# A graph network kernel: node stages as a written-out two-group pipeline, and a score stage with one operand in PSUM

## What was changed

`node_phase` is rewritten. It goes over seven groups (six of four tiles and one of one) in straight-line code, with two sets of buffers. VectorE, ScalarE and TensorE each do parts of the next group between parts of this one. TensorE reads `kept_agg` itself, VectorE writes `kept_x` itself, so the copies `raw`, `hs` (layer 2), the copy into `xs` (layers 1 and 4) and the copy to `kept_x` are gone. The degree roots are made in layer 0 alone and kept. In the score stage the first VectorE step reads `z` in PSUM for one operand and ScalarE's copy for the other, the attention weights are read from a copy in PSUM, and TensorE waits for that first step, no longer for the copy, before it writes `z` anew. The diff, cut to its core (of the rewritten parts the new lines alone):

```diff
             def score(i, h, b):
                 g = number(i, h, b)
                 v.wait_ge(copied, g + 1)
-                v.scalar_tensor_tensor(lk[:, b], lk[:, b], SLOPE, lk[:, b], ALU.mult, ALU.max).then_inc(leaky, 1)
+                v.scalar_tensor_tensor(lk[:, b], z[b][:, :, :], SLOPE, lk[:, b], ALU.mult, ALU.max).then_inc(leaky, 1)
                 v.wait_ge(leaky, g + 1)
-                v.tensor_tensor(lk[:, b], lk[:, b], bc(k["par"][:, ATT, :], [P, G, D], 1), ALU.mult).then_inc(weighed, 1)
+                v.tensor_tensor(lk[:, b], lk[:, b], bc(att[:, 0:D], [P, G, D], 1), ALU.mult).then_inc(weighed, 1)
...
+            v.tensor_copy(att[:, 0:D], k["par"][:, ATT, :]).then_inc(atted, 1)
...
-                past(pe, copied, g - 1)
+                past(pe, leaky, g - 1)
...
+class Norm:
+    def __init__(self, s, k, name):
+        self.k = k
+        self.stats, self.mv = s.sb(f"{name}_stats", [P, 2, NG, 6]), s.sb(f"{name}_mv", [P, 2, NG, 2])
+        self.sd, self.rs = s.sb(f"{name}_sd", [P, 2, NG]), s.sb(f"{name}_rs", [P, 2, NG])
+        self.have_stats, self.have_mv, self.have_sd, self.have_rs, self.normed = (
+            s.sem(f"{name}_{x}") for x in ("have_stats", "have_mv", "have_sd", "have_rs", "normed"))
+    def moments(self, v, i, x, nb):
+        p = i % 2
+        past(v, self.normed, i - 1)
+        for u in range(nb):
+            w = v.bn_stats(self.stats[:, p, u, :], x[:, u, :])
+        w.then_inc(self.have_stats, 1)
+        v.wait_ge(self.have_stats, i + 1)
+        hold(v)
+        for u in range(nb):
+            w = v.bn_aggr(self.mv[:, p, u, :], self.stats[:, p, u, :])
+        w.then_inc(self.have_mv, 1)
+    def root(self, act, i, nb):
+        p = i % 2
+        act.wait_ge(self.have_mv, i + 1)
+        act.activation(self.sd[:, p, 0:nb], self.mv[:, p, 0:nb, 1], ACT.Sqrt, bias=self.k["eps"][:, 0:1]).then_inc(self.have_sd, 1)
+    def apply(self, v, i, x, out, nb):
+        p = i % 2
+        v.wait_ge(self.have_sd, i + 1)
+        v.reciprocal(self.rs[:, p, 0:nb], self.sd[:, p, 0:nb]).then_inc(self.have_rs, 1)
+        v.wait_ge(self.have_rs, i + 1)
+        for u in range(nb):
+            w = v.tensor_scalar(out[:, u, :], x[:, u, :], self.mv[:, p, u, 0:1], self.rs[:, p, u:u + 1], ALU.subtract, ALU.mult)
+        w.then_inc(self.normed, 1)
...
+        tiles = [(t, min(NG, NT - t)) for t in range(0, NT, NG)]
+        n = len(tiles)
+        xs, hs, a, y, tab, rest, at = (s.sb(x, [P, 2, NG, D]) for x in ("xs", "hs", "a", "y", "tab", "rest", "at"))
+        ff = s.sb("ff", [P, 2, 2, NG, D]) if layer == 0 else None
+        back = [s.ps(f"back{q}", [P, NG, D]) for q in range(2)] if layer == 0 else None
+        fp = [s.ps(f"fp{f}", [P, NG, D]) for f in range(2)] if layer == 0 else None
+        mm = [s.ps(f"mm{q}", [P, NG, D]) for q in range(2)]
+        mm2 = [s.ps(f"mm2{q}", [P, NG, D]) for q in range(2)] if layer == 2 else None
+        tp = s.ps("tp", [P, NG, D]) if layer in (0, 2) else None
+        deg = s.sb("deg", [P, 2, NT]) if layer == 0 else None
...
+            def enter(i):
+                t, nb = tiles[i]
+                p, u = i % 2, slice(0, nb)
+                x_i, h_i = k["x"][:, t:t + nb, :], k["h"][:, t:t + nb, :]
+                if layer in (0, 2):
+                    past(v, got_x, i - 1)
+                if layer == 0:
+                    past(v, rooted_in, 2 * (i - 1))
+                    v.tensor_tensor(hs[:, p, u], h_i, row(BIAS, nb), ALU.add).then_inc(fresh, 1)
+                    v.tensor_tensor(xs[:, p, u], x_i, row(L0_B2, nb), ALU.add).then_inc(rooted_in, 1)
+                    v.wait_ge(turned_back, i + 1)
+                    v.wait_ge(fresh, 2 * i + 1)
+                    v.tensor_tensor(hs[:, p, u], hs[:, p, u], back[p][:, u, :], ALU.add).then_inc(fresh, 1)
+                    v.wait_ge(fresh, 2 * i + 2)
+                    first.moments(v, i, hs[:, p], nb)
+                elif layer == 2:
+                    v.tensor_tensor(a[:, p, u], row(L2_B2, nb), col(WEIGHT_SUM, t, nb), ALU.mult)
+                    v.tensor_tensor(xs[:, p, u], x_i, row(L2_B1, nb), ALU.add).then_inc(fresh, 1)
+                    v.wait_ge(fresh, 2 * i + 1)
+                    v.tensor_tensor(xs[:, p, u], xs[:, p, u], a[:, p, u], ALU.add).then_inc(fresh, 1)
+            def inner(i):
+                t, nb = tiles[i]
+                p, u = i % 2, slice(0, nb)
+                past(v, turned, i - 1)
+                first.apply(v, i, hs[:, p], a[:, p], nb)
+                v.wait_ge(rooted_in, 2 * i + 1)
+                v.tensor_tensor(xs[:, p, u], xs[:, p, u], hs[:, p, u], ALU.add).then_inc(rooted_in, 1)
+                v.wait_ge(first.normed, i + 1)
+                v.tensor_tensor(a[:, p, u], a[:, p, u], row(LN2_G, nb), ALU.mult).then_inc(scaled, 1)
+                v.wait_ge(scaled, i + 1)
+                v.tensor_tensor(a[:, p, u], a[:, p, u], row(LN2_B, nb), ALU.add).then_inc(ready, 1)
+            def take(i):
+                t, nb = tiles[i]
+                p, u = i % 2, slice(0, nb)
+                x_i = k["x"][:, t:t + nb, :]
+                if layer in (1, 2):
+                    past(v, relued, i - 1)
+                if table or cuts or layer == 4:
+                    past(v, tabled, i - 1)
+                v.wait_ge(product, i + 1)
+                if layer == 0:
+                    v.wait_ge(rooted_in, 2 * i + 2)
+                    v.tensor_tensor(x_i, mm[p][:, u, :], xs[:, p, u], ALU.add).then_inc(got_x, 1)
+                elif layer == 1:
+                    v.tensor_tensor(y[:, p, u], mm[p][:, u, :], col(DST_ROOT, t, nb), ALU.mult).then_inc(part, 1)
+                    v.wait_ge(part, i + 1)
+                    v.scalar_tensor_tensor(x_i, y[:, p, u], 0.0, x_i, ALU.max, ALU.add).then_inc(got_x, 1)
+                elif layer == 2:
+                    v.tensor_tensor(y[:, p, u], mm[p][:, u, :], col(WEIGHT_SUM, t, nb), ALU.mult).then_inc(part, 1)
+                    v.wait_ge(fresh, 2 * i + 2)
+                    v.tensor_tensor(xs[:, p, u], mm2[p][:, u, :], xs[:, p, u], ALU.add).then_inc(part, 1)
+                    v.wait_ge(part, 2 * i + 2)
+                    v.tensor_tensor(x_i, xs[:, p, u], y[:, p, u], ALU.add).then_inc(got_x, 1)
+                else:
+                    v.tensor_tensor(y[:, p, u], mm[p][:, u, :], col(DST_ROOT, t, nb), ALU.mult).then_inc(part, 1)
+                    v.wait_ge(part, i + 1)
+                    v.tensor_tensor(y[:, p, u], y[:, p, u], row(L3_B1 if layer == 3 else L3_B2, nb), ALU.add).then_inc(whole, 1)
+                if normed_next:
+                    v.wait_ge(got_x, i + 1)
+                    second.moments(v, i, x_i, nb)
+            def leave(i):
+                t, nb = tiles[i]
+                p, u = i % 2, slice(0, nb)
+                x_i = k["x"][:, t:t + nb, :]
+                if normed_next:
+                    past(v, relued, i - 1)
+                    second.apply(v, i, x_i, y[:, p], nb)
+                    v.wait_ge(second.normed, i + 1)
+                else:
+                    v.wait_ge(whole, i + 1)
+                if table or layer == 4:
+                    past(v, stored[p], i // 2 * 16)
+                if cuts:
+                    past(v, left_over, i - 1)
+                if cuts:
+                    v.scalar_tensor_tensor(tab[:, p, u], y[:, p, u], 0.0, col(SRC_ROOT, t, nb), ALU.max, ALU.mult).then_inc(tabled, 1)
+                elif layer == 4:
+                    v.scalar_tensor_tensor(tab[:, p, u], y[:, p, u], 0.0, x_i, ALU.max, ALU.add).then_inc(tabled, 1)
+                elif table:
+                    v.tensor_scalar(tab[:, p, u], y[:, p, u], 0.0, None, ALU.max).then_inc(tabled, 1)
...
+            if layer == 0:
+                for c, name in enumerate(("deg_dst", "deg_src")):
+                    w = v.tensor_scalar(deg[:, c, :], k[name][:, :], 1.0, None, ALU.max)
+                w.then_inc(degree, 1)
+                v.reciprocal(k["cols"][:, WEIGHT_SUM, :], k["weight_src"][:, :])
+                v.wait_ge(rooted, 1)
+                v.reciprocal(k["cols"][:, 0:2, :], deg[:, :, :])
+                enter(0)
+                inner(0)
+                for i in range(n):
+                    if i + 1 < n:
+                        enter(i + 1)
+                    take(i)
+                    if i + 1 < n:
+                        inner(i + 1)
+                    leave(i)
+            else:
+                enter(0)
+                take(0)
+                for i in range(n + 2):
+                    if i + 1 < n:
+                        enter(i + 1)
+                        take(i + 1)
+                    if i < n:
+                        leave(i)
+                    if cuts and 0 <= i - 1 < n:
+                        cut(i - 1)
+                    if cuts and 0 <= i - 2 < n:
+                        cut_again(i - 2)
...
+            def turn(i):
+                t, nb = tiles[i]
+                act.wait_ge(turned, i + 1)
```

(205 more changed lines are left out.)

107 lines of the change are left out of this document (8 added, 99 removed).

## The computation

```python
h = relu(layernorm(x))
# layer 0: attention; score of an edge, in 8 heads of 16
m = leaky_relu(x_l[src] + x_r[dst] + e, 0.2)
alpha = einsum('ehc,hc->eh', m, att)
...                                   # softmax over dst, sums over edges -> agg
h0 = h + agg + bias                   # nodes0
x = x + h0 + gelu(ln(h0) @ W1 + b1) @ W2 + b2
h = relu(layernorm(x))
...                                   # relation sums -> agg
h1 = agg * deg_isqrt                  # nodes1
x = x + relu(h1 + h1 @ loop_weight)
h = relu(layernorm(x))
...                                   # weighted sums -> agg
x = x + (h @ W1.T + b1) + (agg @ W2.T + b2) / wsum    # nodes2
h = relu(layernorm(x)) * out_norm
...                                   # sums over edges -> agg
h = relu(agg @ W1 * in_norm + b1) * out_norm          # nodes3
...                                   # sums over edges -> agg
x = x + relu(agg @ W2 * in_norm + b2)                 # nodes4
```

## Where the time went without the edit

| | us |
|---|---|
| time, median of 3 | 3887.72 (3880.48 to 3892.22) |
| profiled execution, its own time | 3875.75 |
| span of its trace | 3873.9 |
| PE busy in the span | 2395.1 (62%) |
| DVE (VectorE) busy | 2512.5 (65%) |
| ACT (ScalarE) busy | 1158.1 (30%) |
| POOL (GpSimd) busy | 1614.7 (42%) |

### Profiler output for the unedited kernel

One profiled execution on the slowest core, in us unless ns is written; L12 is line 12 of the kernel. 1 busy time (PEld: TensorE's weight loads), 2 busy tenths in 40 slices (PEclk: granted clock), 3 DMA queues, 4 the chain that ended last, 5 costly groups with the idle time before them and its releaser, 6 DMA issues. The chain is left out here.

```text
span 3873.9 us, 65733 instructions
## 1 busy us (share of the span) xinstructions
PE 2395.1 (62%) x17241; PEld 1854.6 (48%) x17242; DVE 2512.5 (65%) x7680; ACT 1158.1 (30%) x3456; POOL 1614.7 (42%) x1673
## 2 busy tenths in 40 slices
PE   1333332477777643935986566547777778659498
PEld 1333332355655433833436555536666666535345
DVE  8677777666666668744778777757787775521302
ACT  0666664111111103731006555532222220110100
POOL 0677775277777400000007777726677760000000
PEclk9999999688888766967996666666666668779698
DMA  2100000366665302604761111114445438334142
GB/s 82 43 15 15 14 15 12 83 160 155 154 157 155 99 0 86 196 0 168 303 265 54 52 52 52 52 33 146 147 149 165 147 122 216 86 136 180 74 170 102
DMA packets 421237, 417.44 MB, mean 108 GB/s; under 512 B 99568, under 2 KB 387312, under 8 KB 409488
## 3 DMA queue, kind: packets, MB, share of 16 engines
q1 hardware_dynamic: 311072, 267.76, 21.6%
q0 software_dynamic: 53248, 89.99, 8.3%
q10 hardware_dynamic: 56816, 58.40, 4.3%
HBM read 249.99 MB, written 165.97 MB: 107 GB/s over the span
## 5 line engine op out<-in xcount | busy, mean ns | idle before, releaser
L1790 POOL DMA_INDIRECT rel_rows<-relation,rel_idx x416 | 396.7, 953 | 809.3 <-issue 809.3
L899 POOL DMA_INDIRECT score_rows<-left,score_ends x416 | 413.7, 994 | 262.3 <-issue 120.0
L602 POOL DMA_INDIRECT records<-sort_rec,sort_place x416 | 403.3, 969 | 241.8 <-issue 128.4
L2164 POOL DMA_INDIRECT messages<-spread_msg,spread_to x416 | 398.4, 958 | 245.8 <-DVE spread_msg L2096 133.2
L1247 PE MATMUL conv_acc<-conv_dense,kept_cuts 128*128 128x512 bf16 (+1 forms) x1500 | 314.2, 371 | 39.3 <-DMA conv_dense<-dense 39.3
L1807 PE MATMUL rel_acc<-rel_hot,rel_rows 128*128 128x128 f32 x832 | 177.6, 381 | 195.7 <-issue 118.0
L1189 PE MATMUL spread_counts<-spread_both,spread_lo 128*128 128x100 bf16 x1216 | 252.2, 360 | 51.2 <-DVE spread_both L1174 51.2
L1202 ACT CAST spread_stage<-spread_counts 128x400 bf16<-128x400 f32 x304 | 149.6, 492 | 434.1 <-PE spread_counts L1189 433.3
L480 PE MATMUL sort_got<-sort_base_hi,sort_oht 128*128 128x25 bf16 x416 | 35.8, 182 | 354.8 <-ACT sort_oht L506 354.8
L929 PE MATMUL score_z<-early_web,score_at_sb 128*128 128x512 f32 x208 | 148.1, 801 | 168.6 <-DMA score_rows<-left,score_ends 114.7
L1807 PEld LDWEIGHTS rel_acc<-rel_hot,rel_rows 128*128 128x128 f32 x832 | 153.2, 276 | 203.6 <-issue 138.4
(11 more groups left out here) (439 smaller groups left out, 6292.7 us busy)
## 6 DMA issues: line engine op xcount, KB each, us to landing
relation<-relation_out SPq DMA_DIRECT2D x50, 1280.0 KB
conv_dense<-dense SPq DMA_DIRECT2D x18, 3200.0 KB
dense<-spread_stage ACTq DMA_DIRECT2D x19, 1600.0 KB
avg_rows<-messages SPq DMA_DIRECT2D x52, 516.0 KB
score_win<-right SPq DMA_DIRECT2D x416, 64.0 KB
leftsrc<-score_rows ACTq DMA_DIRECT2D x52, 512.0 KB, 3.3
gat_rows<-leftsrc SPq DMA_DIRECT2D x52, 512.0 KB
spread_win<-table SPq DMA_DIRECT2D x416, 64.0 KB
```

The lines of the kernel that those rows point to most:

```text
L602: pool.indirect_dma_start(out=d["records"][:, :], out_offset=bass.IndirectOffsetOnAxis(ap=place[:, p, u:u + 1], axis=0), in_=rec[:, p, u, ...
L899: pool.indirect_dma_start(out=rows[:, h, u, :], out_offset=None, in_=d["left"][:, :], in_offset=bass.IndirectOffsetOnAxis(ap=ends[:, h, u: ...
L1790: pool.indirect_dma_start(out=rows[:, h, u, :], out_offset=None, in_=d["relation"][:, :], in_offset=bass.IndirectOffsetOnAxis(ap=idx[:, h, ...
L2164: pool.indirect_dma_start(out=d["messages"][:, :], out_offset=bass.IndirectOffsetOnAxis(ap=to[:, h, u:u + 1], axis=0), in_=msg[:, h, u, :] ...
```

## A guess before measuring

VectorE was taken to bound node layers 1 to 4, a serial chain layer 0, and gathers' issue to be near the score stage's pace. Savings 73 + 28 + 6 = 107 us off 3887.7 gave 3781 us, range 3757 to 3808.

## On the chip

The kernel now needs 3.2% less time.

| | before | after |
|---|---|---|
| time, median of 4 (us) | 3884.1 (3879.55 to 3892.22) | 3758.39 (3752.53 to 3759.53) |
| ratio, with its 95% interval | | 0.9681 (0.9666 to 0.9695) |
| span of the trace (us) | 3873.9 | 3756.6 |

The change takes 125.7 us off (3.2%); the prediction was 107 us off, at 3781 us. The measured time lies in the forecast range of 3757 to 3808 us, but only 1.4 us above its lower end: the direction held, the sizes of several terms did not.

The account below looks back on a forecast made before the run.

Parts of the forecast that it names:

- a node stage's saving comes off the end: Node stages run between barriers with nothing beside them, so time saved in one comes off the kernel's end.
- VectorE would bound layers 1 to 4, for 73 us saved: Node stages of layers 1 to 4: about 38, 61, 28 and 20 us, from 60.5, 90.6, 44.5 and 24.4.
- The forecast's terms for layer 1: Layer 1: VectorE 29.4 us, some 3 off, about 1 for seven groups, 7 to 8 for fill and drain; about 38.
- the fill and drain: Node stages: filling the first group and draining the last adds 7 to 8 us (layers 1, 2), 7 (3), 6 (4).
- the engines took turns because every buffer was single: Node stages, 345.8 us together: single buffers make engines take turns; the change lets them overlap.
- the dropped copies were worth some 3 us in a stage: Dropped copies and repeated roots: some 3 us off each of layers 1, 2 and 4, 1 us off layer 3.
- layer 0 would take 98 us in place of 125.8: Layer 0's node stage: 10 + 6 steps and a short tail, about 98 us, 28 us saved.
- a step does take about 14 us: Layer 0's node stage: a step of four tiles should take about 14 us, one group's chain staying serial.
- the score stage would give 6 us: Score stage: gathers' issue on GpSimd is near the pace; an operand in PSUM may lessen VectorE's disturbance, 6 us.
- `z`, freed later, would not bind: Score stage: the later release of `z` should not bind, as there are two.
- The forecast's case for the other side: `z` stalls TensorE over a microsecond in each of 104 score groups, straight-line stages gain nothing: 3900 us; slower had chance 0.01.

## Looking back

### Why the prediction was right, and where it was not

The measured time, 3758.39 us against 3884.1 before (ratio 0.9681, 0.9666 to 0.9695), lies inside the forecast range of 3757 to 3808 us, 1.4 us from its edge. The main cause is that the five node stages, which run between barriers with nothing beside them, went from 358.4 to 257.4 us in the traces; the score stage's gathers gave another 19.1 us. With the node stages alone changed the kernel took 3766.39 us against 3872.34 (106 us off), with the score stage alone 3846.44 us (26 us off). The node stages' gain has two halves. One is the new order in which VectorE and ScalarE take up the next group: put back, the kernel took 54 us more. The other is ScalarE's copy of the sums, which is gone: put back into a kernel without that order, it made the kernel 1.46%, some 57 us, longer.

**That a node stage's saving comes off the end: right.** The barriers make it so, and the relation, spreading and convolution stages between them kept their lengths within some 4 us.

**That VectorE would bound layers 1 to 4, for 73 us saved: the size was nearly right, 79 us** (23.8, 28.8, 21.5 and 5.2). VectorE's busy time in layer 1 is 27.0 of the 34.6 us between its first matmul and its last instruction; the rest is the first product and short waits. The forecast's terms for layer 1 (29.4 us, less 3, with 1 and 7 to 8 added) make 35 us and not the 38 it gave; cut as the forecast cut it, from 2521.0 to 2558.4 us, the stage took 37.4. Layer 3 was mis-sized: 16.5 us were forecast and 21.5 came. VectorE is busy there for 20.0 of 23.6 us, so the fill and drain cost less than the 7 us that were put down.

**That the engines took turns because every buffer was single, and that the dropped copies were worth some 3 us in a stage: wrong in its cause.** This is the step that failed in the reasoning, though the sum hid it. The forecast priced the dropped copies by VectorE's time alone, which did fall by 1.5 to 3 us in layers 1 to 4, and gave ScalarE's copy of the sums no part in the turns. With VectorE and ScalarE put back in order the kernel took 3803.20 us where 3749 would be the change's time on that chip, so the new order is worth 54 us. With TensorE held to one group as well it took the same, 3801.31 us, so without the new order the second set of product buffers is worth next to nothing. What was left came from a copy. With ScalarE's copy of the sums put back into that kernel the five stages grew from 314.9 to 372.7 us, 57.8 us for 35 copies of about 0.6 us, and in layer 1 from 43.5 to 69.3 us; all the two-group buffers were still there. The copy stood in ScalarE's order behind its last piece of the group before, and TensorE could not begin without it. In layer 4, where ScalarE had no such piece, the same copies cost 0.8 us. What the second buffers in SBUF are worth by themselves no run shows; as the code is written, the new order needs them.

The accounts close so. The stages took 358.4 us before. The new code in seven groups in place of five, with this one copy, without the new order and with TensorE held to one group, took 14 us more (372.7). Without the copy they take 314.9, with TensorE free to run ahead 310.0, with the new order of VectorE and ScalarE 257.4 us. The order brings 32 us in layer 0, 9 in layer 2, 11 in layer 3, 2 in layer 1 and nothing in layer 4. These differences hold what TensorE's clock did too, and that share was not separated: over the five stages its matmuls are busy 124.0 us before and 110.5 after, with the mean granted clock between 0.50 and 0.63 before and between 0.63 and 0.67 after.

**That layer 0 would take 98 us in place of 125.8: mis-sized.** In the same bounds it took 104.9. Its chain through two products and the GELU does stay serial, and a step does take about 14 us, but only three of the five whole steps did (14.35, 14.1 and 14.3 us); two took 16.4 and 16.2, which is 4.6 of the 7 us that were missed. In those the last product's matmuls were slow:

```profile
1668.49 3.78 PE L2130 MATMUL nodes_mm<-early_w,nodes_ff 128*128 128x128 f32 x16 [1.36 <-ACT nodes_ff L2048]
...
1684.60 2.02 PE L2130 MATMUL nodes_mm<-early_w,nodes_ff 128*128 128x128 f32 x16 [1.45 <-ACT nodes_ff L2048]
```

The granted clock of the first was 0.50, 1.2 GHz, and around the second 1.00, 2.4 GHz. In the kernel before, the same product (of five tiles there) took 2.50 us in four of its five groups and 4.02 us in one, so the fast rate in every step was not to be expected. Layer 0 saved 21.7 us and not 28.

**That the score stage would give 6 us: mis-sized, 19 us in the traces.** The mechanism was right. The gathers' mean fell from 994 to 949 ns, and 416 times 45 ns is 18.7 us. The forecast went by the median (944 ns both times) and the longest, which don't say how many gathers were held; the mean stood on the profile's page and was 50 ns over the median, 21 us in all. With the weights alone read from PSUM the mean was 959 ns, so most of the gain is that one operand. The section "Who interferes with whom" of the page "SBUF — State Buffer" of the Trainium skill says that a VectorE instruction with two inputs in SBUF contends with a GpSimd instruction that reads SBUF. The trace agrees: a gather that began at 831.06 us under such steps took 1.44 us and ended 0.09 us after VectorE's. The same section tells of a probe in which `tensor_tensor` did not stall DMAs of GpSimd, and infers that it takes nothing that the making of descriptors needs. For these indirect gathers the measurement says otherwise, and it decides: 116 of 416 took over 1.0 us before, 89 of them beside the `tensor_tensor` by the weights, and with one operand of that step moved to PSUM 31 did.

**That `z`, freed later, would not bind: right.** TensorE's first weight load of a group waited 15.1 us in all for the readers of `z` after, and 23.6 us before. The forecast's case for the other side had a wrong sum: a stall of over a microsecond in each of 104 groups, with no gain elsewhere, would end above 3887.7 + 104, some 3990 us, and not at 3900.

That the number held was in part luck. Layer 0 gave 6 us less than forecast, layers 1 to 4 gave 6 more and the gathers 13 more, and some 6 us that no term foresaw lie in stages that the change doesn't touch.

### What to carry to other kernels

A copy that only moves an operand is not priced by its length: look where it stands in its engine's order, and who cannot start before it. When many instructions of a kind set the pace, compare their mean with their median, for a gap between them times their number is a first estimate of what can be won. Here overlap written into the engines' order paid most in layer 0, where a group's chain passes through several engines (32 us), and little in layer 1, where the next product was already made while this group was finished (2 us).

### What the runs showed of the hardware

Gathers that GpSimd issues were held up by VectorE steps with two operands in SBUF: 994 ns in the mean with two such large steps in a group, 959 with the weights in PSUM, 949 with one operand of each step in PSUM; and 942 where no VectorE step overlapped, in the kernel before. The VectorE step itself hardly changed with its operand in PSUM (693 to 686 ns).

The same product of sixteen matmuls in layer 0 took 2.02 to 2.05 us in four steps of the changed kernel and 3.78 and 3.75 us in two, with the granted clock at 1.00 or 0.50. Why it stood at the lower level in these two was not tried.
